# Four graph layers on one core: which tiles VectorE scores in layers 2 and 3, and where it finishes the last layer's columns

**Profile.** How to read it: one execution, slowest core, us unless ns; L and a number is a source line. 1 busy time by engine, 2 the same in 40 slices (tenths; PEclk the granted TensorE clock), 3 DMA queues, 4 the chain that set the end, 5 groups by cost and what they waited for, 6 DMA issues and landing times.

```text
span 3569.4 us, 86048 instructions
## 1 busy us (share of the span) xinstructions
PE 3283.6 (92%) x36798; PEld 1467.6 (41%) x36798; DVE 3107.5 (87%) x4899; ACT 2981.0 (84%) x2997; POOL 280.0 (8%) x286
## 2 busy tenths in 40 slices
PE   3099999999999998999999999989999999998997
PEld 2033333333333333444444444334444444445776
DVE  4988888988888689899999997998999999978887
ACT  1088888888888888899999999988999999987675
POOL 2000110100100000000000000000000000000233
PEclk9599999999999999999999999999999999999998
DMA  9877877878775211122222212121221222223662
GB/s 142 153 112 115 121 117 119 119 116 122 117 109 96 96 49 61 65 78 72 72 72 72 72 72 72 60 72 60 72 72 72 72 72 84 72 78 142 220 246 83
DMA packets 118080, 347.43 MB, mean 97 GB/s; under 512 B 15296, under 2 KB 84928, under 8 KB 84928
## 3 DMA queue, kind: packets, MB, share of 16 engines
q1 hardware_dynamic: 48048, 272.71, 20.8%
q0 software_dynamic: 67584, 67.12, 20.7%
q10 hardware_dynamic: 2064, 2.10, 0.2%
HBM read 474.02 MB, written 69.21 MB: 152 GB/s over the span
## 4 chain that ended last, share of the span: by engine, by line
PE 53%; ACT 18%; issue 16%; DVE 11%; DMA 1%; POOL 0%; SPq 0%; DVEq 0%; ACTq 0%; POOLq 0%
PE banks L1176 21%; ACT prob L584 12%; PE banks L1163 12%; PE banks L1276 7%; PE banks L1184 6%; DVE scrap L752 4%; PE banks L1151 4%; ACT banks L573 4%; DVE banks L828 3%; DMA h_mem<-in_L_gnn_entity_embs 1%; PE banks L1071 1%; PE banks L1099 1%; ACT rows L496 1%; PE banks L1140 1%; PE banks L1061 0%
## 5 line engine op out<-in xcount | busy, mean ns | idle before, releaser
L752 DVE CUSTOM_DVE_ANT_0 scrap<-t_row,ring 128x1024 int8<-128x1024 f32 x1536 | 1815.9, 1222 | 8.9 <-ACT t_row L588 4.0
L1176 PE MATMUL banks<-prob,h_mem 128*64 128x512 f32 x6144 | 1620.8, 608 | 45.8 <-ACT prob L584 27.4
L584 ACT ACTIVATE prob<-banks,at_col 128x1024 f32<-128x1024 f32 x922 | 1024.1, 1112 | 187.8 <-PE banks L1163 182.8
L828 DVE SCALAR_TENSOR_TENSOR banks<-rows,nb_col 128x1024 f32<-128x1024 f32 x614 | 791.0, 1292 | 319.4 <-ACT prob L584 254.5
L1163 PEld LDWEIGHTS banks<-big_diag,ring 128*64 128x64 fp8e4 x24576 | 764.1, 110 | 681.2 <-issue 422.2
L573 ACT ACTIVATE banks<-rows,tb_col 128x1024 f32<-128x1024 f32 x922 | 1030.0, 1117 | 10.4
L1163 PE MATMUL banks<-big_diag,ring 128*64 128x128 bf16 x24576 | 972.5, 222 | 58.5 <-DVE banks L828 57.8
L584 ACT ACTIVATE prob<-banks,t_col 128x1024 f32<-128x1024 f32 x614 | 680.4, 1108 | 62.8 <-PE banks L1163 62.3
L1151 PEld LDWEIGHTS banks<-rows_sb,sel 3*128 3x128 bf16 x1844 | 86.5, 91 | 757.3 <-ACT banks L573 534.9
L1176 PEld LDWEIGHTS banks<-prob,h_mem 128*64 128x64 f32 x6144 | 307.1, 136 | 186.3 <-ACT prob L584 118.9
L1151 PE MATMUL banks<-rows_sb,sel 3*128 3x512 bf16 x1844 | 358.8, 386 | 2.7 <-ACT banks L573 1.7
(11 more groups left out here) (170 smaller groups left out, 976.4 us busy)
## 6 DMA issues: line engine op xcount, KB each, us to landing
ring<-mask_bytes SPq DMA_DIRECT2D x192, 1024.0 KB, 4.8
ring<-in_adj POOLq DMA_DIRECT2D x128, 512.0 KB, 12.0
mask_bytes<-ring SPq DMA_DIRECT2D x64, 1024.0 KB, 4.3
out_x<-x_cur SPq DMA_DIRECT2D x8, 256.0 KB, 3.7
prob<-in_L_gnn_a SPq DMA_DIRECT2D x6, 0.2 KB, 8.6
prob<-in_L_gnn_W SPq DMA_DIRECT2D x3, 16.0 KB, 8.2
x_cur<-in_x ACTq DMA_DIRECT2D x1, 0.2 KB, 22.2
prob<-in_L_gnn_U SPq DMA_DIRECT2D x1, 16.0 KB, 11.2
```

Source lines behind the costliest of these rows:

```text
L584: act.activation(prob[:, k % PROBS, :], z(k), ACT.Exp, bias=shift[:, lp, jb:jb + 1]).then_inc(exp_done, 1)
L752: dve.tensor_tensor_reduce(scrap[:, no % 2, :], t_row[:, W * c:W * c + W], chunk(g)[:, b, :], 1.0, -3.0e38, ALU.subtract, ALU.max, part_ma ...
L828: dve.scalar_tensor_tensor(out=z(k), in0=rows[:, S % 2, 0, :], scalar=nb_col[:, lp, jb:jb + 1], in1=rows[:, v % 2, 1, :], op0=ALU.max, op1 ...
L1176: last = pe.matmul(banks[F * h:F * h + F, 6, :], x_aug[:, jb, :], prob[:, k % PROBS, BANK * h:BANK * h + BANK], start=fresh, stop=False, s ...
```

**Old kernel.**

| what | value |
| --- | --- |
| median of 3 runs | 3570.82 us (3567.86 to 3572.43) |
| the profiled execution | 3571.21 us, span 3569.4 us |
| TensorE matmul (PE) busy | 3283.6 us, 92% |
| VectorE (DVE) busy | 3107.5 us, 87% |
| ScalarE (ACT) busy | 2981.0 us, 84% |
| last layer's matmuls, L1276 | 255.2 us busy, 24.6 us idle before them, mostly released by DVE L982 |

**Computes.**

```
for layer in 1, 2, 3:                       # ex = entity embeddings (layer 1) or x
    e = leaky_relu(s[:, None] + t[None, :]) # s = x @ (W a1), t = ex @ (W a2)
    att = softmax(where(adj > 0, e, very negative), axis=1)
    x = layernorm(x + elu(att @ values [+ x in layer 1]))
agg = adj.T @ x; deg = adj.sum(axis=0)
x = layernorm(x + relu(agg @ U.T / deg[:, None]))
```

**Modification.** Three things change, and no arithmetic does. In stripes 2 to 8 of layers 2 and 3 the 24 tiles that VectorE scores are listed in `MAX_TILES`. In layer 2's last stripe VectorE scores 31 tiles, all even ones from 2 on. Layer 1, the first stripes of layers 2 and 3, and layer 3's last stripe stay as they were. In the last layer the finishing of a group is cut into five steps, each placed between two conversions (1: reciprocals; 2: multiplies out of PSUM; 3: max with 0 and adding x, which frees the banks; 4: the sum that GpSimd waits for; 5: the sum of squares): in chunk 3 after blocks 1 and 5, in chunk 4 after blocks 1 and 5, in chunk 6 after block 2.

```diff
+COLUMN_STEPS = ((3, 0), (3, 3), (4, 0), (4, 3), (6, 1))
+MAX_TILES = (2, 4, 6, 10, 13, 15, 19, 21, 24, 26, 31, 34, 36, 39, 41, 44, 46, 49, 51, 54, 56, 59, 61, 63)
...
         if L == LAYERS - 1 and s == NS - 1:
             return u < 2
-        return u % 8 not in (2, 5, 7)
+        if L == 0 or s == 0:
+            return u % 8 not in (2, 5, 7)
+        if s == NS - 1:
+            return u == 0 or u % 2 == 1
+        return u not in MAX_TILES
...
-            def from_bytes(g):
+            def from_bytes(g, blocks=DVE_BLOCKS):
...
-                for b in DVE_BLOCKS:
+                for b in blocks:
...
-            def finish_columns(jc, k):
-                if k == 0:
+            def finish_columns(jc, i):
+                if i == 0:
...
+                if i == 1:
...
+                if i == 2:
...
+                if i == 3:
...
-                if k == 1:
+                if i == 4:
                     dve.wait_ge(sq_done, jc + 1)
...
             for g in range(3, NS * NS):
-                from_bytes(g)
-                if g >= NS and g % NS in (1, 3):
-                    finish_columns(g // NS - 1, g % NS // 2)
-            for k in range(2):
-                finish_columns(NS - 1, k)
+                jc, r = g // NS, g % NS
+                for i in range(len(DVE_BLOCKS)):
+                    from_bytes(g, (DVE_BLOCKS[i],))
+                    if jc > 0 and (r, i) in COLUMN_STEPS:
+                        finish_columns(jc - 1, COLUMN_STEPS.index((r, i)))
+            for i in range(len(COLUMN_STEPS)):
+                finish_columns(NS - 1, i)
```

More of the change, by code:

```diff
@@ L998, in _ @@
             lin = [banks[:, 6 + i, 0:SB // 2 * FA].rearrange("p (b f) -> p b f", b=SB // 2) for i in range(2)]
-            def finish_columns(jc, k):
-                if k == 0:
+            def finish_columns(jc, i):
+                if i == 0:
                     dve.wait_ge(lin_ps_done, jc + 1)
                     dve.wait_ge(out_ready, jc)
-                    for i in range(2):
-                        part = slice(SB // 2 * i, SB // 2 * i + SB // 2)
-                        last = dve.reciprocal(e_small[:, 0, part], lin[i][:, :, F])
+                    for h in range(2):
+                        part = slice(SB // 2 * h, SB // 2 * h + SB // 2)
+                        last = dve.reciprocal(e_small[:, 0, part], lin[h][:, :, F])
                     then(last)
                     dve.tensor_scalar(e_small[:, 6, :], e_small[:, 0, :], 0.0, None, ALU.mult)
-                    for i in range(2):
-                        part = slice(SB // 2 * i, SB // 2 * i + SB // 2)
-                        last = dve.tensor_tensor(e_o[:, part, :], lin[i][:, :, 0:F],
+                if i == 1:
+                    for h in range(2):
+                        part = slice(SB // 2 * h, SB // 2 * h + SB // 2)
+                        last = dve.tensor_tensor(e_o[:, part, :], lin[h][:, :, 0:F],
                                                  e_small[:, 0, part].unsqueeze(2).to_broadcast([P, SB // 2, F]), ALU.mult)
                     then(last)
+                if i == 2:
                     dve.scalar_tensor_tensor(out=e_o[:, :, :], in0=e_o[:, :, :], scalar=0.0,
```

**Forecast.** The prediction took TensorE to bound the kernel in all three places, its idleness and the clock lost afterwards being what counts. Its terms: 3571 - 36 (last layer) - 8 (new list) - 4 (layer 2's last stripe) = 3523 us, range 3503 to 3545.

**Outcome.** New time over old: 0.9958, so close to no change.

The changed kernel takes 3556.67 us (median of 5 runs, 3553.67 to 3557.0) against 3570.82 us: a ratio of 0.9958, 95% interval 0.9946 to 0.9969. So it is faster by 14 us, 0.4%. The forecast was 3523 us, with a range of 3503 to 3545.

A forecast was written before the change was run, and what follows sets the result against it.

The forecast's parts named there:

- -36, -4 and -8 us: Gains forecast for the last layer's stepped finishing, layer 2's last stripe, and the new score list in layers 2 and 3.
- The first wrong term: Last layer: granted clock 0.50 for 6 us behind each TensorE stop, losing about 3 us more at each of seven.
- The second wrong term: Last layer: after the change, TensorE stops of up to half a microsecond remain, with the clock kept up.
- unless VectorE then becomes the brake: Layer 2's last stripe: condition on the some 4 us expected from seven scores fewer for ScalarE.
- the forecast's -4 us: Layer 2's last stripe: ScalarE is the fullest, so seven scores fewer for it give some 4 us.
- The forecast of faster: Whole kernel: faster than before, chance 0.94; same 0.03, slower 0.03.
- the named danger that VectorE has too little room: Last layer and layers' scores: VectorE falls behind, stops spread, scores 1.5 us later in 13 stripes; about 3590 us; slower 0.03.

**Why the prediction missed the size.**

**Main cause.** The change is three changes, and only one pays; that one gives 14 us less than forecast. The finishing in steps, run alone, took the kernel from 3570.76 to 3547.84 us. VectorE's 31 scores, in place of 24, in layer 2's last stripe made that stripe 6.6 us longer (133.2 to 139.9 us), and with them taken back the kernel took 3548.22 us against 3556.67. The new list of 24 scores is worth nothing that can be measured (3548.22 us with it, 3547.84 without). The forecast had -36, -4 and -8 us for these three; the traces show -21.8, +6.6 and -4.6 + 3.5. The misses are 14, 11 and 7 us; 2 us more were lost before the lists of scores differ.

**The last layer: right mechanism, sizes wrong.** The prediction said that in the last layer VectorE finishes a group in one block, that TensorE stops for 2.73 us in each of seven groups, that its clock falls behind the stop, and that with the finishing in steps both nearly go. The fall of the clock went, the stops were halved. The idle time at the seven stops fell from 19.1 to 9.7 us and the matmuls' own time from 255.2 to 242.9 us, by 9.4 and 12.3 us, which together are 21.7 us. The forecast was seven times 5.7 us (2.73 for the stop and 3 for the clock), less what short stops would leave: 36 us.

The first wrong term is the clock's. The prediction took 3 us for each stop, 21 us in all, from the 6 us at 0.50 behind the first. At every second stop the lower clock ends sooner. Windows of 8 us from TensorE's restart, at the first two stops of the old kernel and at one of the new (length, then PE, PEld, DVE, ACT, POOL busy, clock, DMA share, GB/s):

```profile
3314.00:3322.00 8.00, 7.96 (x22) 6.30 (x23) 8.00 (x11) 3.18 (x3) 4.12 (x5) 0.61 0.34 131
3350.80:3358.80 8.00, 8.00 (x28) 6.43 (x29) 8.00 (x11) 4.15 (x4) 4.12 (x5) 0.79 0.36 131
...
3369.00:3377.00 8.00, 8.00 (x34) 6.14 (x35) 8.00 (x13) 5.42 (x6) 3.70 (x2) 1.00 0.59 204
```

The old kernel's seven windows have 0.61, 0.79, 0.64, 0.79, 0.66, 0.80 and 0.66: together they lose 16.4 us of full clock, not 21. One stop had been read and multiplied by seven.

The Trainium skill, page "TensorE: Matmul & The Clock Gate", section "What's actually happening", says that the gate passes all or half of the pulses by how busy TensorE has recently been. The 0.50 behind stops of 2.73 us and the 1.00 behind those of 1.36 us agree with it.

Of these 16.4 us the matmuls' time got back only 12.3. The rest fits a term that the prediction did not have: behind each new stop TensorE runs at full clock, but its weight loads wait for single blocks. The waits of the weight loads for VectorE's blocks at and between the seven stops (total, times, longest), before and after:

```profile
PEld banks L1276 <- DVE adj_f L982: 22.4, 8, 3.2
PEld banks L1287 <- DVE adj_f L988: 17.0, 20, 1.9
```

Seven of the 20 are the stops, 1.8 us each; the others are about a third of a microsecond each, some 4 us in all (an estimate: 17.0 less seven times 1.8), and the profile counts TensorE as busy meanwhile.

The second wrong term is what remains of the stops: "up to half a microsecond" was forecast, 1.36 us is there. The prediction had seen that VectorE has 0.29 us free in a chunk, but summed VectorE's own work only. It put the fifth step's wait for another engine at nothing. In that step VectorE sums squares that GpSimd computes from the fourth step's result, and it stood for 2.66 us because they came late. Before the change GpSimd took 4.68 us from its first operation to the end of the squares; afterwards it took 7.35 us, which is longer by about VectorE's wait, and its first small operation 4.82 us in place of 1.16. The old kernel, at the first of its stops:

```profile
3313.30 7.80 DVE L982 TENSOR_SCALAR adj_f<-ring 128x1024 fp32r<-128x1024 int8 x10
3313.47 1.16 POOL L481 TENSOR_SCALAR e_small<-e_small 128x8 f32<-128x8 f32 x1 [33.02 <-DVE e_small L1018]
...
3316.78 1.37 POOL L484 TENSOR_TENSOR e_x<-e_o 128x512 f32<-128x512 f32 x1
```

With the fifth step moved one chunk on, the last layer became 8.1 us shorter still (286.8 to 278.7 us) and the stop fell to 0.27 us. So the wait in that step, and its place, are shown as the cause of the stop. Why GpSimd became slower stays open. With VectorE idle the same small operation took 0.24 us, so VectorE's work beside it plays a part; but VectorE converted without a gap behind it in the old kernel too, and there it was done after 1.16 us.

The Trainium skill, page "SBUF — State Buffer", section "SBUF: two separate sides", says that VectorE and GpSimd share a pair of ports as an exclusive lock: a GpSimd operation, or a VectorE operation of certain kinds (a mode that uses two ports, or two inputs in SBUF), holds the pair for the whole instruction and blocks the other. The longer durations agree with it in kind; no run here shows whether the conversions are of such a kind, and none took the port away.

**Layer 2's last stripe: wrong side.** The prediction called ScalarE the fullest engine there, from one window of 100 us (ScalarE 96.44, VectorE 91.71), and gave seven scores to the other engine as a gain, "unless VectorE then becomes the brake". It does. The window's mean hid that VectorE idles mostly at the stripe's start, where no row maxima are due. In shorter windows of the old kernel it is all but full for the 40 us behind that (the columns as above):

```profile
2193.80:2215.00 21.20, 19.14 (x220) 8.59 (x220) 11.75 (x17) 20.18 (x26) 0.71 (x2) 1.00 0.15 51
2215.00:2235.00 20.00, 18.37 (x222) 7.91 (x222) 19.47 (x29) 19.92 (x25) 1.11 (x2) 1.00 0.16 54
2235.00:2255.00 20.00, 17.86 (x222) 7.57 (x218) 19.93 (x32) 19.26 (x21) 4.33 (x4) 1.00 0.15 54
```

VectorE is busy for 11.75 of the first 21.2 us, and for 19.47 and 19.93 of the next 20. After the change:

```profile
2215.00:2235.00 20.00, 16.70 (x201) 6.99 (x200) 19.93 (x30) 17.51 (x20) 1.35 (x2) 1.00 0.15 54
2235.00:2255.00 20.00, 16.18 (x200) 6.75 (x198) 19.93 (x30) 16.96 (x19) 4.46 (x4) 1.00 0.16 54
2255.00:2275.00 20.00, 17.80 (x206) 7.28 (x202) 19.76 (x36) 16.79 (x19) 0.65 (x2) 0.91 0.15 54
```

VectorE has nothing left to give, ScalarE now has 2.5 to 3.2 us free in 20, and TensorE does less in the same time (201 and 200 matmuls in place of 222). Over the stripe TensorE's waits for scores rose from 3.0 to 13.7 us and those for exponentials fell from 7.3 to 3.7. That it is VectorE's load and not the pattern of even tiles was shown with all 31 scores kept and 14 of the 56 row maxima cut to half their columns: the stripe was back at 133.6 us (one run). With that VectorE was as busy as before the change (118.05 us to 117.38) and ScalarE less so (120.98 to 127.81), and the stripe was still no shorter than the 133.2 us before. So the forecast's -4 us failed twice: VectorE became the brake, and where it was kept from that, a less busy ScalarE made nothing shorter. What sets the 133 us stays open.

**The new list of 24: little to win.** The prediction gave 8 us, from 35.4 us of TensorE's waits for scores over all stripes, as if idle time taken away were time won. In layer 2's stripes 2 to 7 the waits for scores did fall, from 16.4 to 6.7 us, and those for exponentials from 6.2 to 4.0; but the matmuls' own busy time rose from 675.4 to 680.5 us, at a granted clock of 1.00 in both, and the stripes became 4.6 us shorter only (117.33 to 116.83 us in a middle one). In layer 3, where VectorE has fewer finishing steps, the waits for scores were 5.4 us before and after, the busy time rose from 676.1 to 680.5 us, and the stripes became 3.5 us longer (116.05 to 116.83 us in a middle one). Why the matmuls take longer stays open; in a middle stripe of layer 3 their weight loads wait 7.8 us for exponentials in place of 7.2, which is part of it.

**What held.** The forecast of faster, the place of the main gain and its mechanism, and the named danger that VectorE has too little room: in layer 2's last stripe it became the brake, and in the last layer the stops shrank without going.

**What to carry to other kernels.**

Before work is moved from one engine to another, look at both in windows as short as the stretch where the work lands: a mean over 100 us hid that VectorE, to which the work went, was already full for long stretches of them. Idle time that goes is not yet time won: here part of it came back as longer matmul time. When a block of work is cut into steps between others, count for each step what it waits for on other engines, and what lead the earlier steps have left by then; a step that waits is better put where the lead is whole. A cost that recurs should be read at two or three of its places before it is multiplied.

**What was not expected of the hardware.**

A stop of TensorE of 2.73 us was followed by a granted clock of 0.50 for some microseconds, one of 1.36 us was not: between 3300 and 3400 us the mean was 0.91 before and 1.00 after. In the kernel with 24 scores in layer 2's last stripe one stop lasted 1.70 us, and there the clock averaged 0.79 over the next 8 us. Stops of the same 2.73 us cost unlike amounts, 2.7 to 3.1 us of full clock and 1.6 to 1.7 us in turn. A shorter stop can therefore give back more than the idle time that it saves: here 12.3 us of matmul time beside 9.4 us of idle time.

The same GpSimd operation on 128x8 elements took 0.24 us with VectorE idle, and 1.16, 4.82 or 6.63 us beside VectorE's conversions, according to the kernel.
